# Small bf16 products that nothing reads, ahead of TensorE's transposes from the second attention to the first sorted block

### Which function is being tuned?

```python
...
x = x + jnp.tanh(g_ffn[0]) * _L0_ffn_ref(_layernorm(x, axis=-1), ...)   # ends in: gelu(integrated @ refine_w1 + b1) @ refine_w2 + b2
...
def _L1_xattn_ref(hidden_states, visual_hidden_state):
    fusion_scores = jnp.einsum('bsd,bvd->bsv', hidden_states, visual_hidden_state)
    fusion_probs = jax.nn.softmax(fusion_scores, axis=-1)
    fusion_output = jnp.einsum('bsv,bvd->bsd', fusion_probs, visual_hidden_state)
    return fusion_output

def _L1_ffn_ref(x, Wr, br, W1, b1, W2, b2, W3, b3):
    ...
    logits = xt @ Wr + br
    pr, idx = jax.lax.top_k(logits, 2)
    w = jax.nn.softmax(pr, axis=-1)
    onehot = jax.nn.one_hot(idx, W1.shape[0], dtype=x.dtype)
    cw = jnp.einsum('tk,tke->te', w, onehot)
    y = jnp.zeros_like(xt)
    for e in range(W1.shape[0]):
        h = jax.nn.silu(xt @ W1[e] + b1[e]) * (xt @ W2[e] + b2[e])
        y = y + (h @ W3[e] + b3[e]) * cw[:, e:e + 1]
    return y.reshape(b, s, d)
...
x = x + jnp.tanh(g_xattn[1]) * _L1_xattn_ref(_layernorm(x, axis=-1), ctx_1024)
x = x + jnp.tanh(g_ffn[1]) * _L1_ffn_ref(_layernorm(x, axis=-1), ...)
return x
```

### What does the change do?

A helper `keep_clock(dst, times)` issues products of the bf16 identity with itself, 128 columns each, into a PSUM bank that is free at that point and is overwritten afterwards. Six stand ahead of the columns of chunks 2 and 3 of the second attention, four ahead of each of the eight transposes of the probabilities, eight ahead of each of the four transposes of rows for the routing, and 32 ahead of the first block's transpose: 108 in all. In `transpose_probs` and `rows_to_columns` the wait for the data is moved behind the wait for the bank, so that the products stand between the two.

```diff
--- before.py
+++ after.py
@@ -1941,6 +1941,10 @@
                                                 start=(m == 0), stop=(m == 1))
                 last.then_inc(refined_psum, 1)
 
+            def keep_clock(dst, times):
+                for _ in range(times):
+                    nc.tensor.matmul(dst[:, 0:P], identb[:], identb[:], start=True, stop=True)
+
             def second_columns(c):
                 pe.wait_ge(refine_h_ready, 4)
                 if c == 1:
@@ -1949,6 +1953,8 @@
                     pe.wait_ge(x2_ready, NC)
                 if c == 3:
                     pe.wait_ge(xT_ready, turn(2, 2))
+                if c >= 2:
+                    keep_clock(refine_bank(c, "columns"), 6)
                 pe.wait_ge(xn_ready, norm_of(2, c))
                 for t in range(TC):
                     last = nc.tensor.transpose(refine_bank(c, "columns")[:, t * P:(t + 1) * P], xn[:, c * TC + t, :], ident[:])
@@ -1966,11 +1972,12 @@
                 last.then_inc(scores_psum, 1)
 
             def transpose_probs(b):
-                pe.wait_ge(exp2_done, b + 1)
                 if b:
                     pe.wait_ge(probsT_ready, b)
                 else:
                     pe.wait_ge(soft_done, 6 * NC)
+                keep_clock(bank[2], 4)
+                pe.wait_ge(exp2_done, b + 1)
                 for k in range(2):
                     for q in range(2):
                         last = nc.tensor.transpose(bank[2][:, k * S + q * P:k * S + (q + 1) * P], probs2[:, b % 2, q, k * P:(k + 1) * P], ident[:])
@@ -1997,10 +2004,11 @@
                     gate_parts(it, c)
             def rows_to_columns(c):
 
-                pe.wait_ge(xn_ready, norm_of(3, c))
                 pe.wait_ge(refine_h_ready, 2 * NC)
                 if c:
                     pe.wait_ge(xT_ready, turn(3, c - 1))
+                keep_clock(bank[6], 8)
+                pe.wait_ge(xn_ready, norm_of(3, c))
                 for t in range(TC):
                     last = nc.tensor.transpose(bank[6][:, t * P:(t + 1) * P], xp[:, c * TC + t, 0, 0:D], ident[:])
                 last.then_inc(xT_psum, 1)
@@ -2115,6 +2123,7 @@
                                             start=(m == 0), stop=(m == MT - 1))
                 last.then_inc(down_psum, 1)
 
+            keep_clock(bank[6], 32)
             rows_T(0)
             rows_T(1)
             for j in range(BLOCKS):
```

### What did one profiled run look like?

How to read it: one execution, slowest core, us unless ns; L and a number is a source line. 1 busy time by engine, 2 the same in 40 slices (tenths; PEclk the granted TensorE clock), 3 DMA queues, 4 the chain that set the end, 5 groups by cost and what they waited for, 6 DMA issues and landing times.

```text
span 665.7 us, 9908 instructions
## 1 busy us (share of the span) xinstructions
PE 571.5 (86%) x3307; PEld 341.2 (51%) x3318; DVE 430.9 (65%) x1054; ACT 308.0 (46%) x630; POOL 205.7 (31%) x214
## 2 busy tenths in 40 slices
PE   3878898988998699899999999998665469999994
PEld 1433444444443144344444444456555369999993
DVE  4788787887368879778335765677667334444445
ACT  2554365555667563455353525445333134444441
POOL 3819301010033686001750000010365723333331
PEclk9795798999999799899999999998976769999996
DMA  8694780000059300000021000002022568999965
GB/s 265 153 190 118 121 167 4 2 2 2 1 182 302 122 0 0 1 0 0 0 89 38 1 0 0 0 1 15 0 52 69 160 194 286 333 328 324 326 225 198
DMA packets 48198, 71.14 MB, mean 107 GB/s; under 512 B 11420, under 2 KB 35300, under 8 KB 47860
## 3 DMA queue, kind: packets, MB, share of 16 engines
q1 hardware_dynamic: 45156, 65.55, 34.0%
q0 software_dynamic: 2272, 4.69, 1.9%
q10 hardware_dynamic: 720, 0.27, 0.2%
HBM read 59.12 MB, written 21.29 MB: 121 GB/s over the span
## 4 chain that ended last, share of the span: by engine, by line
PE 42%; DVE 10%; issue 4%; SPq 4%; DMA 3%; ACT 3%; another core or an unknown queue 1%; POOL 0%; DVEq 0%; POOLq 0%; ACTq 0%
PE psum L1875 19%; PE psum L2103 5%; PE psum L2114 3%; PE psum L1804 3%; PE psum L1806 3%; DMA wb<-in_wall_dram 3%; PE psum L1872 2%; SPq L575 2%; DVE hidden L1242 1%; PE psum L1964 1%; PE psum L1928 1%; PE psum L1873 1%; SPq L591 1%; PE psum L1940 1%
## 5 line engine op out<-in xcount | busy, mean ns | idle before, releaser
L1875 PE MATMUL psum<-hidden,ew 128*128 128x512 f32 x320 | 145.5, 598 | 0.5
L834 ACT ACTIVATE probs<-psum 128x512 f32<-128x512 f32 x128 | 72.8, 596 | 59.4 <-PE psum L1663 58.8
L1875 PEld LDWEIGHTS psum<-hidden,ew 128*128 128x128 f32 x320 | 61.4, 192 | 71.7 <-issue 70.5
L1101 DVE TENSOR_REDUCE negmax<-psum 128x4 f32<-128x1024 f32 x64 | 76.7, 1217 | 22.2 <-PE psum L1640 22.1
L1570 DVE SCALAR_TENSOR_TENSOR gated<-psum,wb,silu_g 128x128 f32<-128x128 f32 x156 | 43.8, 344 | 64.3 <-ACT silu_g L1021 46.9
L2103 PE MATMUL psum<-xbT,wb 128*128 128x128 f32 x624 | 79.5, 282 | 1.9 <-DMA wb<-in_wall_dram 1.4
L1021 ACT ACTIVATE silu_g<-psum,wb 128x128 f32<-128x128 f32 x156 | 44.5, 368 | 73.6 <-PE psum L2103 44.5
L2103 PEld LDWEIGHTS psum<-xbT,wb 128*128 128x128 f32 x624 | 75.5, 198 | 3.5 <-DMA wb<-in_wall_dram 2.8
L777 POOL DMA_INDIRECT sorted_y<-yb,xb x39 | 37.3, 957 | 80.6 <-DVE yb L1562 80.6
L635 POOL TENSOR_SCALAR rstd<-meanvar 128x4 f32<-128x4 f32 x16 | 4.9, 307 | 169.4 <-DVE meanvar L1039 169.0
L1663 PE MATMUL psum<-stacks 50*128 50x256 bf16 x256 | 49.0, 292 | 7.8 <-ACT probs L834 4.1
(11 more groups left out here) (253 smaller groups left out, 995.0 us busy)
## 6 DMA issues: line engine op xcount, KB each, us to landing
wb<-in_wall_dram SPq DMA_DIRECT2D x39, 516.0 KB
wb<-in_wall_dram SPq DMA_DIRECT2D x39, 256.0 KB
sorted_x<-in_slots_dram SPq DMA_DIRECT2D x1, 9815.0 KB, 32.7
stacks<-stacked SPq DMA_DIRECT2D x12, 384.0 KB, 9.1
xb<-sorted_x SPq DMA_DIRECT2D x39, 65.0 KB
stacked<-parts SPq DMA_DIRECT2D x6, 384.0 KB, 3.4
back<-sorted_y SPq DMA_DIRECT2D x4, 512.0 KB, 5.3
stacked<-parts SPq DMA_DIRECT2D x6, 256.0 KB, 3.4
```

What stands on the lines that cost most here:

```text
L834: nc.scalar.activation(probs[:, g % 2, h % 4, :, :], s2[n % 2].rearrange("p (k q) -> p k q", k=2), ACT.Exp, scale=float(HD) ** -0.5).then_ ...
L1101: nc.vector.tensor_reduce(negmax[:, p].rearrange("p h q -> p (h q)"), psum[:, i:i + 2, :].rearrange("p h (q k) -> p (h q) k", q=2), AX.X, ...
L1875: last = nc.tensor.matmul(dst, ew2[:, j, cols], hidden[:, k - 1, j, c, :], start=False, stop=(j == 3))
```

### How long did it take before?

| | us |
|---|---|
| median of three executions | 666.54 (665.06 to 669.8) |
| the profiled execution, its own time | 667.48 |
| its span in the profile | 665.7 |
| TensorE (matmuls) busy | 571.5 (86%) |
| VectorE busy | 430.9 (65%) |
| ScalarE busy | 308.0 (46%) |
| GpSimd busy | 205.7 (31%) |

### What did the forecast say?

Between second attention and sorted blocks, a chain of VectorE, ScalarE, TensorE and GpSimd steps sets the pace, no engine full, TensorE paying at half clock. 666.5 + 1.1 (fillers on path) - 1.4 (clock) gives 666.2 us, range 661.5 to 670.5.

### What happened to the run time?

Slower: a run takes 0.58% more time than it did.

The changed kernel takes 672.13 us in the median against 667.56 us for the kernel before, 36 executions each; the ratio is 1.0058 (95% interval 1.0034 to 1.0082). It is slower by a little over half a per cent, outside the forecast range. Its profiled execution spans 670.3 us, that of before 665.7 us.

The account below looks back on a forecast made before the run.

Parts of the forecast that it names:

- that is hidden: First two blocks: the 32 last products push them back 2 to 4 us, absorbed by ScalarE's 12.65 us wait and TensorE's idling.
- Neither is TensorE's to move: Start of the blocks: ScalarE's first silu at 533.91 us and TensorE's first down product at 538.12 us do not depend on TensorE.
- The rival: Fillers bring no clock and TensorE's longer code shifts remote waits: blocks start 4 us later, 670.5 us; no separate chance given.
- The cost on the path in the second attention: Four fillers ahead of each first probability transpose, where TensorE works without a break: about 3 x 0.24 = 0.7 us.
- The price of one filler: Each 128-column product estimated at 0.06 us, or 0.12 us at half clock; all fillers together 6 to 13 us, mostly in waits.
- The gain: Second attention to routing: partly recovered clock gives 1.4 us; at best score products 1.9 us, later transposes and logits 1 us.
- the sum: Whole kernel: 666.5 us plus 1.1 us of fillers on the path minus 1.4 us of clock gain, about 666.2 us.

### Why was the prediction wrong?

**Main cause.** The 32 small products ahead of the first block's transposes make most of the loss. Put into the kernel before with nothing else they gave 670.47 us against 667.39 us, a ratio of 1.0059 (1.0018 to 1.0100), where the whole change has 1.0058 (1.0034 to 1.0082). With only these 32 taken out of the changed kernel it took 665.48 us, ratio 1.0013 (0.9965 to 1.0061), an interval that excludes neither no loss nor the whole. Where the loss arises is read from one trace of each kernel: from the start of the routing's last rank products to the end of the third block's up products it takes 26.1 us before and 29.4 us with the 32 alone, 28.4 us in the changed kernel and 25.1 us in that without the 32.

**The step that failed: "that is hidden".** The prediction saw ScalarE, VectorE and TensorE idle for some ten microseconds ahead of the first gate, and took that for slack that could absorb 2 to 4 us of TensorE's time. It is not slack but a standstill: ScalarE leaves what is ready undone for over ten microseconds, and TensorE, where it had products ready, ran them one at a time with gaps of up to 1.75 us. What gets through ahead of the standstill's end is done, and the rest comes after it. In the kernel before the last rank products are at 517.20 us, the row transposes of the first two blocks at 518.90 us, ScalarE's copies at 519.38 us, and the up products of both blocks are finished at 524.96 us. With the 32 products the transposes end at about 526.4 us and the copy, then ready, waits until 540.55 us.

From the end of GpSimd's last scatter of sorted rows to the end of the third block's up products it takes 9.3 us before (534.03 to 543.31 us), 8.4 us in the changed kernel without the 32 (526.66 to 535.06 us), 11.6 us in the changed kernel (537.54 to 549.17 us) and 12.6 us with the 32 alone (533.79 to 546.36 us). The difference, 2.3 us and 3.3 us against the kernel before, is what two blocks of up products, 3.53 us and 1.95 us in the changed kernel and the first of them at the 1.2 GHz level, cost behind the standstill, less the first down products, which before stood there as well. With the same 32 products behind the row transposes, so that ScalarE's copies came first, it was 9.3 us as before (534.77 to 544.10 us). By the last of the 39 blocks the two kernels with the 32 ahead of the transposes are 1.0 us and 1.5 us behind the kernel before, counted from the last rank products; later steps of single blocks differ by as much from trace to trace, so what remains of the 3 us at the end rests on the medians.

**"Neither is TensorE's to move" was right, and pointed the wrong way.** The standstill's end is indeed not TensorE's. It goes with GpSimd's sixteen late scatters, those of the second half of the tokens: with these left out (and so half of the tokens' rows missing from the blocks) the kernel took 652.67 us against 667.69 us, ratio 0.9787, and ScalarE's longest remote wait was 0.5 us instead of 12.65 us. In that kernel the 32 products changed nothing that can be measured: 652.30 us, ratio 0.9805 (0.9749 to 0.9861) beside 0.9787 (0.9728 to 0.9846). These intervals are wider than the loss in question; the traces have 12.4 us with the 32 and 11.9 us without, where 26.1 us became 29.4 us with the scatters in place. So by the traces the 32 cost most of their time only together with the standstill. But from an end that cannot be moved it does not follow that work ahead of it is free. The question to ask was what stands ready to run in that window, and whether it would still be started in time.

**The rival's price was about right, for another reason.** The prediction had a slower way, 4 us later to 670.5 us, by remote waits that TensorE's longer code would shift; the change cost 4.6 us by the medians and 3.9 us by the ratio. Yet ScalarE's program is unchanged, its wait grew from 12.65 us to 20.56 us because it now starts at an earlier instruction, and its end came 3.0 us after the last scatter. One part may be as that rival had it: both kernels with the small products of the second attention have a further remote wait of ScalarE ahead of the copy for the last columns, 4.2 us and 3.1 us, which the kernels without them do not show. What makes it was not tried.

**The cost on the path in the second attention was sized about right, with one term missing.** Forecast were 0.7 us ahead of the first probability transposes; from the score products just ahead of these (456.80 us before, 458.72 us after) to the refining's next down products (469.09 us and 471.92 us) the changed kernel takes 13.20 us instead of 12.29 us, 0.9 us more. Missed were the eight ahead of the first row transposes for the routing: there the data is ready and the bank is what comes last, so the fillers stand after the wait and not in it. By that transpose the difference has grown to 1.3 us (18.18 us instead of 16.90 us). The price of one filler, 0.06 us at full clock and 0.12 us at half, holds: four took 0.22 us from the first to the transposes behind them (465.36 to 465.58 us), and the 32 took 3.37 us (522.41 to 525.78 us), 0.055 us and 0.105 us each. The Trainium skill's page "TensorE: Matmul & The Clock Gate" (section "Wait — 56ns, not 53.3ns?") states 55.6 ns and 106.7 ns from start to start for 128 columns; by that, the trace agrees.

**The gain was over-sized.** Counted were 1.4 us from a higher clock. The granted clock of 480 to 490 us did rise, from 0.57 to 0.84, but the eight score products went only from 3.78 us to 3.33 us, 0.45 us of the 1.9 us at stake, and in the changed kernel without the 32 they took 3.78 us. The next eight ran at 3.51 us in the changed kernel, where before they took 1.89 us, as TensorE had idled for 3.04 us ahead of them while ScalarE sat in a remote wait of 4.2 us. Over the whole stage, from the same score products to the last rank products, the changed kernel takes 62.1 us and the one without the 32 takes 62.3 us, where it was 60.4 us before and 60.6 us with the 32 alone. So the small products of this stage lose 1.7 to 1.9 us there by the traces, where the sum had a gain of 0.3 us; in the medians this does not show, as the kernel with only these was not measurably slower.

**What stays open.** Which part of a scatter brings the other engines to rest was not tried, nor whether the scatters do it alone. The first six of the sixteen ran between 513.96 and 521.29 us in the kernel before with ScalarE, VectorE and TensorE at work; the standstill follows when weight loads are under way too (DMA share 0.57 from 520 to 530 us before, 0.75 in the changed kernel). Without the scatters the weight loads alone brought none. With the 32 products moved behind the row transposes (668.59 us, ratio 1.0025, 0.9987 to 1.0064) TensorE ran single matmuls with gaps of 0.17 to 1.75 us that no semaphore explains, which points to the supply of instructions; this was argued from the gaps alone. The Trainium skill's page "Runtime: NRT & Kernel Launch" (section "Instruction fetch mechanics") states that each engine's sequencer fetches its code in blocks over a DMA queue of its own and that this is mostly hidden; no run here shows whether it is these fetches that are held up. The trace of before has one packet of 8 KB on the instruction queues between 520 and 540 us, which does not decide it.

### What carries over to other kernels?

Idle time in a profile is slack only if an engine could have worked in it. Where several engines rest at once with a remote or unknown releaser, look at what slips in just before: here a delay of 3.4 us there was not absorbed, but pushed two blocks of products to the other side. Small products to hold the clock are free only where they stand in a wait that ends after them and delay nothing that another engine is about to take. No kernel tried here gained measurably by them: the 32 ahead of the transposes that feed the blocks cost 3.2 us by the traces where the standstill followed and 0.5 us where there was none, and eight in the same place nothing that could be measured.

### What did the hardware show that I had not expected?

GpSimd's indirect scatters, one every 1.26 us, each of 128 rows of 520 bytes, went with a standstill of other engines. ScalarE ran nothing for 12.65 us before and 20.56 us after. For the steps from the count of the blocks to the shares VectorE took 10.4 us before (518.90 to 529.27 us) and 6.8 us after, without the scatters 4.2 us (516.19 to 520.41 us). SyncE sent three weight loads over 20.5 us instead of 5.9 us. The DMA engines were not full: their share in the changed kernel was 0.75 from 520 to 530 us and 0.36 from 530 to 540 us. Full work resumed 2.8 to 3.0 us after the last scatter in three traces (534.03 to 536.85 us before, 537.54 to 540.55 us after, 533.79 to 536.55 us with the 32 alone). Leaving these sixteen out was worth 15 us, over three times what the change cost.

The clock did answer to a run of small products when real work followed at once: without the scatters, the first block's up products took 3.75 us after an idle TensorE and 2.02 us behind 32 fillers.
